# Second layer of a four-layer graph network: the radial weights are applied to the features before the rotation by the edge's angle

**Profile.** How to read it: one execution, slowest core, us unless ns; L and a number is a source line. 1 busy time by engine, 2 the same in 40 slices (tenths; PEclk the granted TensorE clock), 3 DMA queues, 4 the chain that set the end, 5 groups by cost and what they waited for, 6 DMA issues and landing times.

```text
span 3004.6 us, 35255 instructions
## 1 busy us (share of the span) xinstructions
PE 1702.2 (57%) x7305; PEld 1320.8 (44%) x7305; DVE 2140.0 (71%) x4286; ACT 519.7 (17%) x1857; POOL 2015.1 (67%) x2109
## 2 busy tenths in 40 slices
PE   0001101144427997888888885555498657777773
PEld 0000000144414554666666664443255456666663
DVE  7599978988876886999999995555653345555552
ACT  0001100233322221121222211000243301111111
POOL 7777777477764774776666653777577745777775
PEclk9999995555555655555555555555576578887886
DMA  8812121476632433111111111221122300000000
GB/s 62 76 38 64 43 58 24 105 166 146 149 85 47 96 87 80 24 27 24 26 26 26 25 25 24 38 38 36 24 48 47 53 14 13 16 17 17 17 17 11
DMA packets 408368, 147.24 MB, mean 49 GB/s; under 512 B 326006, under 2 KB 382217, under 8 KB 408296
## 3 DMA queue, kind: packets, MB, share of 16 engines
q1 hardware_dynamic: 301024, 63.98, 10.9%
q0 software_dynamic: 62720, 39.11, 8.2%
q10 hardware_dynamic: 44552, 43.40, 6.8%
HBM read 67.42 MB, written 66.20 MB: 44 GB/s over the span
## 4 chain that ended last, share of the span: by engine, by line
DVE 38%; issue 23%; POOL 16%; PE 13%; DMA 4%; ACT 2%; DVEq 2%; another core or an unknown queue 1%; POOLq 0%; ACTq 0%; SPq 0%
POOL row L609 11%; PE bank L944 8%; DVE late L1817 5%; POOL out L623 5%; DVE early L1454 4%; DVE early L1880 4%; DVE msg L1827 3%; DVE early L1455 3%; DVE late L1800 2%; DMA row<-edge_x,win 1%; DVE msg L1824 1%; PE bank L795 1%; PE bank L807 1%; DVE early L1718 1%
## 5 line engine op out<-in xcount | busy, mean ns | idle before, releaser
L609 POOL DMA_INDIRECT row<-states,win x784 | 766.7, 978 | 322.9 <-issue 222.4
L641 POOL DMA_INDIRECT row<-in_x,win x392 | 392.8, 1002 | 126.2 <-issue 114.9
L944 PE MATMUL bank<-late,zs 128*128 128x128 f32 x1568 | 278.6, 360 | 154.2 <-DVE msg L1890 144.6
L1718 DVE TENSOR_TENSOR_SCAN early<-flag,early,bank 32x512 f32<-32x512 f32 x192 | 241.2, 1256 | 152.5 <-DMA flag<-cont_d 59.1
L944 PEld LDWEIGHTS bank<-late,zs 128*128 128x128 f32 x1568 | 270.7, 273 | 166.5 <-issue 166.5
L1880 DVE TENSOR_TENSOR early<-bank,kept_g 128x2048 f32<-128x2048 f32 x49 | 112.3, 2291 | 250.1 <-PE bank L935 250.1
L727 PE MATMUL bank<-ident,early 128*128 128x128 f32 x116 | 38.6, 445 | 433.0 <-DVEq L1468 374.1
L609 POOL DMA_INDIRECT row<-edge_x,win x196 | 210.3, 1073 | 90.5 <-issue 50.9
L623 POOL DMA_INDIRECT out<-row,win_p x196 | 205.9, 1050 | 89.8 <-issue 57.2
L623 POOL DMA_INDIRECT out<-early,win_p x196 | 194.7, 993 | 92.7 <-issue 57.5
L609 POOL DMA_INDIRECT row<-res_g,win x196 | 209.4, 1069 | 66.3 <-issue 54.0
(11 more groups left out here) (372 smaller groups left out, 3762.6 us busy)
## 6 DMA issues: line engine op xcount, KB each, us to landing
flag<-cont_d SPq DMA_DIRECT2D x196, 64.0 KB
states<-early SPq DMA_DIRECT2D x49, 256.0 KB
row<-states,win POOLq DMA_INDIRECT x784
kept_g<-in_x ACTq DMA_DIRECT2D x39, 320.0 KB, 3.6
states<-kept_g ACTq DMA_DIRECT2D x39, 320.0 KB
out<-kept_g ACTq DMA_DIRECT2D x39, 320.0 KB
kept<-row SPq DMA_DIRECT2D x147, 64.0 KB
row<-in_x,win POOLq DMA_INDIRECT x392
```

The costliest lines, as they stand in the source:

```text
L609: pool.indirect_dma_start(dest, None, tab, bass.IndirectOffsetOnAxis(win[:, turn, j, slot, c:c + 1], 0))\
L641: pool.indirect_dma_start(row[:, s, c, j * F:(j + 1) * F], None, x, bass.IndirectOffsetOnAxis(win[:, turn, j, s, c:c + 1], 0))\
L944: last = pe.matmul(psum[1 + s % 2][:, 0:P].rearrange("p (c e) -> p c e", c=GC), w3_d[:, q, :], v3[:, q, :, :], start=(q == 0), stop=(q == 15))
L1718: v.tensor_tensor_scan(agg[:, s, :], flag[:, s, :], bank(s)[0:F, :], 0.0 if first else agg[:, (s - 1) % FEW, GE - 1:GE], ALU.mult, ALU.add)\
```

**Starting point.**

| | before |
|---|---|
| time, median of 3 (lowest to highest) | 2998.54 us (2995.91 to 3000.34) |
| the profiled execution: its time, its span | 3006.4 us, 3004.6 us |
| TensorE matmuls, VectorE, ScalarE, GpSimd busy | 57%, 71%, 17%, 67% |
| second layer, 1300 to 1400 us: TensorE, VectorE, ScalarE, GpSimd busy | 84.85, 93.25, 20.22, 66.73 us |
| granted TensorE clock there | 0.50 |

**Reference program.**

```python
RS = [(8, 0), (8, 1)]
R_DIM = sum((mo * mi * (2 * min(lo, li) + 1) for mo, lo in RS for mi, li in RS))     # 384
y = spherical_harmonics(rel_vec)                    # order 0 (1), order 1 (3), order 2 (5)
radial = relu(w * w1 + b1) @ w2 + b2                # per edge: 384 coefficients
# out[u, o] = sum over v, i, q of radial[u, v, q] * norm * (W3J_q . y)[o, i] * f[v, i]
```

**Modification.** The features are no longer turned ahead of the weighing. The raw vector components are laid out as three rows of eight by ScalarE (`apart`), multiplied by the 24 coefficients of every output-and-q, and reduced over eight inputs at a time to nine numbers per output (`narrow`); a tenth comes from the scalars. Then the eight outputs are turned: seven of the ten numbers times a 3x7 matrix of the edge (`turning`), reduced over seven, and added to the other three. The order of the coefficients and of the edge's matrix in memory changes with it. The scalar coefficients now fill two banks, two columns each, without a second buffer for the next group, and a semaphore `l1_weighed0` frees them. The chain of a group has 9 waits instead of 6.

```diff
@@ -52,7 +52,8 @@
 AT_1, AT_2 = GEO, GEO + 1
 U_S, U_D = N, N + 4 * EP
 TOP_KEY = 300000.0
-AT_HAR, AT_W, AT_Y1, AT_ROT = 0, 16, 17, 20
+AT_HAR, AT_W, AT_TURN = 0, 16, 17
+COUPLE_LINKS = 9
 
 
 def wigner(l1, l2, l3):
...
@@ -362,14 +363,17 @@
         zs_flat = zs[:, :, :].rearrange("p s e -> p (s e)")
 
         hid = zs[0:2 * F + 1, :, :]
-        c1f, c0f, ctf, ptf, p1f = carve(late, (2 * GC * 3 * F, 2 * GC * 2 * 8, 6 * GC * 3 * 8, GC * 8 * 3,
-                                                       GC * 8 * 3 * F))
-        cpl1 = c1f.rearrange("p (s c o w) -> p s c o w", s=2, c=GC, o=3)
-        cpl0 = c0f.rearrange("p (s c w) -> p s c w", s=2, c=GC)
-        ctmp = ctf.rearrange("p (i c q v) -> p i c q v", i=3, c=GC, q=6)
-        ptmp = ptf.rearrange("p (c v i) -> p c v i", c=GC, v=8)
-        prod1 = p1f.rearrange("p (c u o w) -> p c u o w", c=GC, u=8, o=3)
-        prod0 = ctf[:, 0:GC * 8 * 16].rearrange("p (c u w) -> p c u w", c=GC, u=8)
+        direct_f, first_f, inner_f, all_f, narrow_f, turned_f, scalar_f, apart_f = carve(
+            late, (2 * GC * 3 * 8, GC * 3 * 64, GC * 8 * 3, GC * 8 * 9 * 8, GC * 8 * 10, GC * 8 * 3 * 7, GC * 2 * 8, 2 * GC * 3 * 8))
+        direct = direct_f.rearrange("p (s c t v) -> p s c t v", s=2, c=GC, t=3)
+        apart = apart_f.rearrange("p (s c i v) -> p s c i v", s=2, c=GC, i=3)
+        prod0 = first_f.rearrange("p (c t u v) -> p c t u v", c=GC, t=3, u=8)
+        inner = inner_f.rearrange("p (c v i) -> p c v i", c=GC, v=8)
+        rotated = inner_f.rearrange("p (c u o) -> p c u o", c=GC, u=8)
+        prod1 = all_f.rearrange("p (c u i v) -> p c u i v", c=GC, u=24, i=3)
+        narrow = narrow_f.rearrange("p (c u j) -> p c u j", c=GC, u=8)
+        prod2 = turned_f.rearrange("p (c u o j) -> p c u o j", c=GC, u=8, o=3)
+        scalars = scalar_f.rearrange("p (c t u) -> p c t u", c=GC, t=2)
         msg = sb("msg", [P, FEW, GC, F])
         ends = msg
 
...
@@ -881,18 +885,17 @@
 
             def radial1(g, s, k):
                 tick(S("l1_hid"), g + 1)
-                tick(S("l1_multiplied"), g * 2 - 3)
-                for c in range(GC):
-                    last = pe.matmul(psum[3 + s % 2][:, c * P:(c + 1) * P], hid[:, s, c * P:(c + 1) * P], w2r[:, 256:384],
-                                     start=True, stop=True)
-                last.then_inc(S("l1_radial0"), 1)
-                for pair in range(2):
-                    tick(S("l1_multiplied"), g * 2 + (pair - 1))
-                    for c in range(2):
-                        at = (2 * pair + c) * P
-                        last = pe.matmul(psum[1 + pair][:, c * 256:(c + 1) * 256], hid[:, s, at:at + P], w2r[:, 0:256],
-                                         start=True, stop=True)
-                    last.then_inc(S("l1_radial"), 1)
+                for rest, name in ((192, "l1_radial0"), (0, "l1_radial")):
+                    for pair in range(2):
+                        if rest:
+                            tick(S("l1_weighed0"), g)
+                        else:
+                            tick(S("l1_multiplied"), g * 2 + (pair - 1))
+                        for c in range(2):
+                            at = (2 * pair + c) * P
+                            last = pe.matmul(psum[(3 if rest else 1) + pair][:, c * 192:(c + 1) * 192], hid[:, s, at:at + P],
+                                             w2r[:, rest:rest + 192], start=True, stop=True)
+                        last.then_inc(S(name), 1)
 
             def turn_msg(tag, ready):
                 def f(g, s, k):
...
@@ -1179,9 +1182,9 @@
 
                 act.wait_ge(rows_in.sem(s), rows_in.after("l1", s, k + 1))
                 need(act, S("l1_coupled"), g - 1)
-                act.copy(cpl0[:, s % 2, :, 0:8], row[:, s, :, 0:8])
-                act.copy(cpl1[:, s % 2, :, :, 8:F].rearrange("p c o (v q) -> p c o v q", q=3)[:, :, :, :, 0],
-                         row[:, s, :, 8:F].rearrange("p c (v o) -> p c o v", o=3)).then_inc(S("l1_direct"), 1)
+                act.copy(direct[:, s % 2, :, 0, :], row[:, s, :, 0:8])
+                act.copy(direct[:, s % 2, :, 1, :], row[:, s, :, 0:8])
+                act.copy(apart[:, s % 2, :, :, :], row[:, s, :, 8:F].rearrange("p c (v i) -> p c i v", i=3)).then_inc(S("l1_direct"), 1)
 
             for s in range(FEW):
                 act.wait_ge(rows_kept.sem(s), rows_kept.end("geo", s))
...
@@ -1207,8 +1210,9 @@
             v.memset(ones[:, :], 1.0)
             link(v.memset(xt[2 * F:2 * F + 1, :, :], 1.0))
             dve.wait_ge(S("att_in"), 96)
-            har, y1s = geo_o[:, :, AT_HAR:AT_HAR + 16], geo_o[:, :, AT_Y1:AT_Y1 + 3]
-            rot = geo_o[:, :, AT_ROT:AT_ROT + 18].rearrange("p c (i q o) -> p c i q o", i=3, q=2)
+            har = geo_o[:, :, AT_HAR:AT_HAR + 16]
+            turning = geo_o[:, :, AT_TURN:AT_TURN + 21].rearrange("p c (o j) -> p c o j", o=3)
+            y1s, rot = turning[:, :, :, 6], turning[:, :, :, 0:6].rearrange("p c o (q i) -> p c i q o", q=2)
             vec = att_o
             v.tensor_copy(geo_o[:, :, AT_W], wgt_o)
             link(v.tensor_tensor(quad[:, :, :], vec, vec, ALU.mult))
...
@@ -1288,14 +1292,13 @@
             link(v.memset(wsr[0:2 * F, HEADS:HEADS + F], 0.0))
             link(v.tensor_reduce(wsr[0:2 * F, 0:HEADS], wsc[:, :, :], AX, ALU.add))
             v.tensor_scalar(mix0[:, :], mix0[:, :], 1.0 / HEADS, None, ALU.mult)
-            r1 = w2r[:, 0:256].rearrange("p (u w) -> p u w", u=8)
-            r0 = w2r[:, 256:384].rearrange("p (u w) -> p u w", u=8)
-            v.tensor_copy(r1[:, :, 0:8], w2a[:, 128:192].rearrange("p (u v) -> p u v", u=8))
-            into, from_a = r1[:, :, 8:32].rearrange("p u (v q) -> p u v q", q=3), w2a[:, 192:384].rearrange("p (u v q) -> p u v q", u=8, q=3)
-            v.tensor_scalar(into[:, :, :, 0], from_a[:, :, :, 0], norm1 / sqrt(3.0) * c0, None, ALU.mult)
-            v.tensor_copy(into[:, :, :, 1:3], from_a[:, :, :, 1:3])
-            v.tensor_scalar(r0[:, :, 0:8], w2a[:, 0:64].rearrange("p (u v) -> p u v", u=8), norm0 * c0, None, ALU.mult)
-            v.tensor_scalar(r0[:, :, 8:16], w2a[:, 64:128].rearrange("p (u v) -> p u v", u=8), norm0 / norm1, None, ALU.mult)
+            into, from_a = (t[:, n:n + 192].rearrange(f"p (u {order}) -> p u q v", u=8, q=3)
+                            for t, n, order in ((w2r, 0, "q v"), (w2a, 192, "v q")))
+            v.tensor_scalar(into[:, :, 0, :], from_a[:, :, 0, :], norm1 / sqrt(3.0) * c0, None, ALU.mult)
+            v.tensor_copy(into[:, :, 1:3, :], from_a[:, :, 1:3, :])
+            v.tensor_copy(w2r[:, 192:256], w2a[:, 128:192])
+            v.tensor_scalar(w2r[:, 256:320], w2a[:, 0:64], norm0 * c0, None, ALU.mult)
+            v.tensor_scalar(w2r[:, 320:384], w2a[:, 64:128], norm0 / norm1, None, ALU.mult)
 
             v.tensor_scalar(centring[:, :], ident[0:F, 0:F], -1.0 / F, None, ALU.add)
             v.tensor_scalar(ident2[:, :], ident[:, :], 2.0, None, ALU.mult)
...
@@ -1784,47 +1787,54 @@
 
 
                 b = s % 2
-                chain = Chain(dve, S("l1_couple_step"), g * 6)
+                chain = Chain(dve, S("l1_couple_step"), g * COUPLE_LINKS)
                 dve.wait_ge(rows_in.sem(s), rows_in.after("l1", s, k + 1))
                 need(dve, S("l1_msg"), g - FEW + 1)
-                f0 = row[:, s, :, 0:8]
                 f1 = row[:, s, :, 8:F].rearrange("p c (v i) -> p c v i", i=3)
                 here = bass.ds(g * GC, GC)
-                y1s = kept_g[:, here, AT_Y1:AT_Y1 + 3]
-                t1 = cpl1[:, b, :, :, 8:F].rearrange("p c o (v q) -> p c o v q", q=3)
-                v.tensor_tensor(cpl1[:, b, :, :, 0:8], y1s.unsqueeze(3).to_broadcast([P, GC, 3, 8]),
-                                f0.unsqueeze(2).to_broadcast([P, GC, 3, 8]), ALU.mult)
-                v.tensor_tensor(ptmp[:, :, :, :], y1s.unsqueeze(2).to_broadcast([P, GC, 8, 3]), f1, ALU.mult)
-                for i in range(3):
-                    at = AT_ROT + 6 * i
-                    last = v.tensor_tensor(ctmp[:, i, :, :, :], kept_g[:, here, at:at + 6].unsqueeze(3).to_broadcast([P, GC, 6, 8]),
-                                           f1[:, :, :, i].unsqueeze(2).to_broadcast([P, GC, 6, 8]), ALU.mult)
+                y1s = kept_g[:, here, AT_TURN:AT_TURN + 21].rearrange("p c (o j) -> p c o j", o=3)[:, :, :, 6]
+                yield chain(v.tensor_tensor(inner[:, :, :, :], y1s.unsqueeze(2).to_broadcast([P, GC, 8, 3]), f1, ALU.mult))
+                yield chain(v.tensor_reduce(direct[:, b, :, 2, :], inner[:, :, :, :], AX, ALU.add))
+                dve.wait_ge(S("l1_direct"), g + 1)
+                for pair in range(2):
+                    dve.wait_ge(S("l1_radial0"), g * 2 + (pair + 1))
+                    two = slice(2 * pair, 2 * pair + 2)
+                    last = v.tensor_tensor(prod0[:, two, :, :, :].rearrange("p c t u v -> p (c t) u v"),
```

(41 more changed lines are left out.)

**Outcome.** The edit hardly moved the run time (-0.24%).

The changed kernel takes 2990.2 us, the kernel before 2996.32 us beside it (medians of 13 runs each). The ratio is 0.9976, with a 95% interval of 0.9968 to 0.9984: the change saves about 7 us (5 to 10). The profiled execution has a span of 2992.1 us. Later runs were made on other chips, on which the kernel before takes 3011 to 3014 us; each is therefore given as a ratio to the kernel before on its own chip.

What follows compares the result with a forecast made beforehand. VectorE was taken to bound the second layer, per group: minus 0.61, minus 0.2, plus 0.14 and plus 0.55 us net about minus 0.1 us, times 49 minus 5 us. Forecast 2,995 us, range 2,978 to 3,016.

Steps and rivals of the forecast that it cites:

- VectorE sets the pace, TensorE has 15 us in 100 free and doesn't take over: Second layer: VectorE, busy 93 of 100 us, bounds each 12.77 us group; TensorE's columns per group stay 1,536.
- 608 elements fewer at 1.0 ns, three strided products gone, two more instructions: VectorE's coupling work per group: 8,416 to 7,808 elements, minus 0.61 us; strided products minus 0.2; added instructions plus 0.14.
- Three more waits and steps that become dependent: VectorE's chain in each group: added waits and newly dependent stretches cost 0.1 to 0.3 us each, plus 0.55 in all.
- An address computed in the open at each of the four short turning products: Turn at the group's end: 0.22 us exposed at each product, 0.33 at two links, half a microsecond more; 3,020 us.
- the 0.2 us of the three products that read every third value: VectorE, per group: products taking 405 ns beside 348 ns for as many in a row go, about minus 0.2 us.
- the sign: Whole kernel: net minus 0.1 us per group; chances faster by over 0.2% 0.37, within 0.2% 0.32, slower 0.31.

**Why the prediction was right.**

The prediction was a net of about 5 us less, called close to no change, and 2,995 us in a range of 2,978 to 3,016; measured were 2990.2 us, about 7 us less than before (5 to 10). The main cause of the outcome: VectorE sets the pace of the second layer, and one group of its instructions became 0.15 us shorter (12.94 to 12.79 us, over four groups), which in 49 groups is the whole gain. Large terms nearly cancel in it: leaving out the turn ahead of the weighing gave back 1.88 us, the products with the vector coefficients and the reductions gave back 1.51 us, and the scalar products took 0.56 and the turn of the outputs 2.70 us.

- **VectorE sets the pace, TensorE has 15 us in 100 free and doesn't take over.** Right. In the changed kernel VectorE's gaps ended with its own results. With the turn of the outputs left out a group lost 2.02 us, all that VectorE's rows gave for the left-out instructions (1.10 and 0.89 us), and the kernel some 97 us. At the 10.76 us a group of that run TensorE was 99% busy, so 15 in 100 was the whole of its reserve.
- **608 elements fewer at 1.0 ns, three strided products gone, two more instructions: minus 0.61, minus 0.2, plus 0.14, together minus 0.67 us a group.** Borne out by the rows. The products fell from 949 ns at 768 elements to 752 ns at 576, 1.03 ns an element. The means of all of VectorE's coupling instructions add up to 11.48 us a group before and 10.96 us after, 0.52 us less; two more instructions overlap their neighbours by some 0.08 us each, which makes about 0.68 us.
- **Three more waits and steps that become dependent, plus 0.55 us.** The size fits: 0.68 us less of work and 0.15 us less of time leave 0.53 us for it. Part of it is plain idle time, 6.75 us in 100 before and 8.96 us after, or 0.27 us a group; the rest is overlap lost between neighbours, worked out as what remains. The gain went here. With two independent instructions placed behind the waits of the turn, a group fell by a further 0.36 us and the kernel to 0.9919 of the time before.
- **An address computed in the open at each of the four short turning products, the way to 3,020 us.** It came once and not four times. The sequencer's address work of 71 ns for the first of them started only when the reduction ahead had ended, within one gap of 0.16 us; the work for the other three, some 80 ns each, ran under the products, which took 1.06 us as one block.

The step that was off is where the prediction saw the 0.2 us of the three products that read every third value: it counted them as a gain of the new order. The size was right, but ScalarE's copy gives them without the new order. The kernel before with that copy alone took 0.9955 of the time before (0.9939 to 0.9972, and 0.9955 again with VectorE's wait for the copy kept at its old place too), against 0.9976 for the whole change. Its group lost 0.34 us: 0.20 us by the three products, and 0.13 us since the register arithmetic for the wait's value had moved from behind a wait for VectorE's own result to a place among independent work. Without that second part, taking 0.20 from 0.15 us, the move of the turn by itself costs about 0.05 us a group. This difference is worked out from the traces of those runs; it was not run by itself. Nor can the new order do without the copy, since 2,304 elements in place of 576 would be read that way: without it, each product took 936 ns in place of 752 and the kernel 1.0094 of the time before.

That the sign came out is in part luck. The three waits were put at 0.1 to 0.3 us each; the low end of all three would have given some 18 us less, the high end some 11 us more.

**What to carry to other kernels.**

When an engine is full, count its elements, but then list for each short instruction which one it needs: here a dependent chain of short steps took back 0.53 us of the 0.68 us saved, and two independent instructions, moved behind waits, won 0.36 us of 12.8. Try the parts of a change one by one: here a strided read undone by an engine that was 20% busy was worth more than the reordering it came with. Keep register arithmetic for wait values and addresses out of the places behind a wait for the engine's own result.

**What the runs showed that was not expected.**

- Reading fp32 values 12 bytes apart cost VectorE 0.32 ns an element on top of 1.0, in a product whose other operand came from PSUM (936 against 752 ns for 576 elements) and 0.34 ns where it came from SBUF (405 against 340 ns for 192).
- A fulfilled wait whose value is already in a register cost nothing that could be seen (0.51 us with and without it between the same two instructions). With the arithmetic for its value at that place the step took 0.64 us, though the record of the arithmetic is only 40 ns long: the arithmetic, the wait and the start of the next instruction then follow one another behind the result, where else they are done before it.
- The branch of the loop lengthens VectorE's gap from 0.35 to 0.89 us once in four groups, in the kernel before and in the changed one alike. The record of the branch itself is 56 ns long and lies in that gap.
